# Token stage: ScalarE scales the last level of T for eight slots, TensorE sums in another order without clock products, and GpSimd's last level comes in three pieces

**Trace summary.** One profiled execution on the slowest core, in us unless ns is written; L12 is line 12 of the kernel. 1 busy time (PEld: TensorE's weight loads), 2 busy tenths in 40 slices (PEclk: granted clock), 3 DMA queues, 4 the chain that ended last, 5 costly groups with the idle time before them and its releaser, 6 DMA issues.

```text
span 304.9 us, 8476 instructions; the slowest of 8 cores (304.3 to 304.9 us)
## 1 busy us (share of the span) xinstructions
PE 264.4 (87%) x2481; PEld 236.3 (78%) x2481; DVE 215.6 (71%) x569; ACT 170.6 (56%) x363; POOL 178.9 (59%) x143
## 2 busy tenths in 40 slices
PE   0066789789999999999999999996879999999990
PEld 0065689778989898988888998984769899999960
DVE  4998568889898998989898989898563232233224
ACT  2150467775767676666767676765154455444331
POOL 0789729156565647474746565664602978888710
PEclk9999999999999999999999999999999999999997
DMA  6893037979669667496596455455104866300001
GB/s 130 203 333 122 2 115 147 279 227 185 197 195 169 198 180 199 114 192 186 169 196 185 145 149 166 135 180 152 58 0 124 218 205 189 98 0 3 0 1 70
DMA packets 10253, 44.33 MB, mean 145 GB/s; under 512 B 1760, under 2 KB 2656, under 8 KB 10208
## 3 DMA queue, kind: packets, MB, share of 16 engines
q1 hardware_dynamic: 10208, 43.79, 53.7%
HBM read 43.19 MB, written 0.59 MB: 144 GB/s over the span
## 4 chain that ended last, share of the span: by engine, by line
PE 70%; DVE 15%; issue 7%; ACT 3%; POOL 2%; DMA 1%; DVEq 1%; ACTq 0%; POOLq 0%
PE bank L205 41%; PE bank L1067 21%; PE bank L1117 3%; DVE bank L268 2%; PE bank L1073 2%; DVE cv L706 1%; POOL wlo L887 1%; DVE wolo L652 1%; DVE Z L714 1%; PE bank L1015 1%; DMA tok_par<-in_tokpar 1%; DVE tok_T L273 1%; DVE tok_T L267 1%; ACT acc L260 1%; DVE acc L853 0%
## 5 line engine op out<-in xcount | busy, mean ns | idle before, releaser
L887 POOL TENSOR_TENSOR wlo<-stage,whi 128x1024 fp32r<-128x1024 f32 x49 | 122.8, 2509 | 2.0 <-ACT whi L341 2.0
L205 PE MATMUL bank<-hhi,whi 128*128 128x268 f32 (+1 forms) x260 | 77.6, 299 | 0.4 <-POOL wlo L887 0.3
L205 PE MATMUL bank<-hhi,wlo 128*128 128x268 f32 (+1 forms) x260 | 74.2, 285 | 0.0
L205 PE MATMUL bank<-hlo,whi 128*128 128x268 f32 (+1 forms) x260 | 74.0, 284 | 0.0
L1067 PE MATMUL bank<-wohi,ys 128*128 128x512 f32 x192 | 71.1, 412 | 1.4 <-DVE wolo L654 0.6
L932 POOL TENSOR_TENSOR M<-Z,G 128x256 f32<-128x256 f32 x32 | 23.9, 747 | 68.9 <-DVE Z L714 66.6
L341 ACT ACTIVATE whi<-stage 128x1024 fp32r<-128x1024 f32 x49 | 51.8, 1058 | 12.0 <-DMA stage<-in_w_mix 7.6
L706 DVE SCALAR_TENSOR_TENSOR cv<-bank,par,cv 128x256 f32<-128x256 f32 x96 | 46.4, 484 | 12.2 <-ACT cv L446 3.3
L205 PEld LDWEIGHTS bank<-hhi,whi 128*128 128x128 f32 x260 | 48.9, 188 | 6.2 <-issue 5.2
L205 PEld LDWEIGHTS bank<-hlo,whi 128*128 128x128 f32 x260 | 49.0, 189 | 0.1
L205 PEld LDWEIGHTS bank<-hhi,wlo 128*128 128x128 f32 x260 | 48.8, 188 | 0.0
(11 more groups left out here) (179 smaller groups left out, 482.7 us busy)
## 6 DMA issues: line engine op xcount, KB each, us to landing
stage<-in_w_mix SPq DMA_DIRECT2D x32, 768.0 KB, 5.7
stage<-in_w_ffn SPq DMA_DIRECT2D x16, 768.0 KB, 4.8
DEC<-decay SPq DMA_DIRECT2D x16, 256.0 KB, 7.1
stage<-in_w_bc SPq DMA_DIRECT2D x1, 512.0 KB, 5.7
out<-acc SPq DMA_DIRECT2D x2, 256.0 KB, 2.4
tok_x<-in_x SPq DMA_DIRECT2D x1, 136.0 KB, 2.3
par<-in_par SPq DMA_DIRECT2D x1, 128.0 KB, 5.6
w_dt<-in_w_dt SPq DMA_DIRECT2D x1, 128.0 KB, 8.1
```

What stands on the lines that cost most here:

```text
L205: mm = nc.tensor.matmul(outs, wx[i % WSLOTS][:, wcol], hx(k), start=(k == 0 and nth == 0), stop=(k == KE - 1 and nth == 2))
L887: tt(wlo[i % WSLOTS][:], stage[i % STAGES][:, 0:2 * E], whi[i % WSLOTS][:].bitcast(F32), ALU.subtract).then_inc(wt["lo"], 1)
```

**Starting point.**

| What | Value |
| --- | --- |
| Median of three runs | 306.27 us |
| Profiled execution | 306.39 us |
| Span of its slowest core (core 2) | 304.9 us |
| TensorE busy in the span | 264.4 us (87%) |
| VectorE, ScalarE, GpSimd busy | 215.6, 170.6, 178.9 us |
| Granted TensorE clock, 18 to 60 us | 1.00 |
| TensorE busy, 28 to 30 us, clock products included | 2.00 of 2.00 us |
| Clock products between groups of sums (L960) | 16 records at 27.64, 2.05 us |
| ScalarE copy or function of 128x64 (L370) | 0.24 us |
| ScalarE idle ahead of the first copy to Y (L382) | 10.0 us |
| GpSimd's last addition on T (L273) | 28.50, 0.73 us |
| Transposes (L994) and step products (L1015) in the chain that ended last | 0.82 and 2.58 us |

**Computes.**

```python
dtA = A * dt[:, None]
Ct = B[None] * C / (1.0 - dtA / 2) * dt[:, None]
dA = (1.0 + dtA / 2) / (1.0 - dtA / 2)
dA_log = jnp.log(dA)
l = jnp.arange(L, dtype=jnp.float32)
V = jnp.exp(dA_log[:, :, None] * l)
K = 2.0 * jnp.einsum('chn,hnl->chl', Ct, V).real
...
h = _L0_tok_ref(x, ..., 512)
h = _layernorm(h + _L0_attn_ref(h, ...), axis=-1)
h = _layernorm(h + _L0_ffn_ref(h, ...), axis=-1)
```

**Change tried.** ScalarE takes over the last level of T for slots 0 to 7. It does not add the cross terms: it writes the real-scaled half into T and the two cross products into `cross` (a part of the GpSimd scratch that slots 0 to 7 do not use there), and TensorE adds them in PSUM with 16 more products per group. VectorE makes a negated copy of the imaginary power, `neg`, and its remaining levels run in a new order. The products on the identity ahead of the fifth group are gone. The order of the groups in part 0 becomes 8-11, 0-3, 22-25, 26-29, 4-7, 30-33. GpSimd finishes its last level in three pieces of four slots in place of pieces of four and eight.

```diff
--- before.py
+++ after.py
@@ -51,10 +51,11 @@
 PARTS = ((0, 48), (48, 64), (64, TT))
 OWN = 22
 SPLIT = 12
-PIECES = ((0, 8), (8, SPLIT), (SPLIT, 16), (16, OWN))
-POOL_PIECES = ((OWN, 26), (26, TI))
-POOL_WAIT = 16
-SLOTS = tuple(range(SPLIT)) + tuple(range(OWN, TI)) + tuple(range(SPLIT, OWN))
+SHARE = 8
+PIECES = ((SHARE, SPLIT), (SPLIT, 16), (16, OWN))
+POOL_PIECES = ((OWN, 26), (26, 30), (30, TI))
+SLOTS = (tuple(range(SHARE, SPLIT)) + tuple(range(4)) + tuple(range(OWN, 30)) + tuple(range(4, SHARE))
+         + tuple(range(30, TI)) + tuple(range(SPLIT, OWN)))
 
 
 WCOLS = 3 * E
@@ -124,6 +125,7 @@
             V = tb("tok_V", [P, 2, TI, LB])
             T = tb("tok_T", [P, 2, TI, AC])
             tmp_t = tb("tok_tmp_t", [P, 2, TI * AC // 2])
+            neg = tb("tok_neg", [P, SHARE])
             Y = tb("tok_Y", [P, (MAIN_GROUPS + 1) * P])
         DEC = sb("DEC", [P, NJ, 2 * CP * CHUNK])
         cv = sb("cv", [P, 2, NB, CHUNK])
@@ -181,7 +183,7 @@
         pgate = ph
         pup = [bank[:, 5, 0:TOK], bank[:, 2, 0:TOK]]
 
-        t = sems("tok_", "x par exp dv pw v0 t0 pool T TP mm Y tr X2 hi lo")
+        t = sems("tok_", "x par exp dv pw v0 t0 pool base T TP TA mm Y tr X2 hi lo")
         c = sems("const_", "ident par bpar msk A bias w_dt eye ones eps eT0")
         s_stage = [sem(f"stage{i}") for i in range(STAGES)]
         s_dec = [sem(f"dec{i}") for i in range(len(DEC_PARTS))]
@@ -271,6 +273,8 @@
             re, im = z[:, 0, lo:hi, n:2 * n], z[:, 1, lo:hi, n:2 * n]
             put(tt(re, re, of[:, 1], ALU.subtract if sign > 0 else ALU.add))
             last(tt(im, im, of[:, 0], ALU.add if sign > 0 else ALU.subtract))
+
+        cross = tmp_t[:].rearrange("p k (i n) -> p k i n", n=AC // 2)[:, :, 0:SHARE]
 
         def part_of(tmp, n, lo, hi):
 
@@ -372,6 +376,12 @@
             nc.scalar.activation(one[:, 0, 1:, :], one[:, 0, 0:1, :].to_broadcast([P, 2 * CP - 1, CHUNK]), ACT.Copy).then_inc(g["eye"], 1)
             act.wait_ge(g["eye"], 1)
             nc.scalar.activation(one[:, 1], one[:, 0], ACT.Copy).then_inc(g["eye"], 1)
+            act.wait_ge(t["base"], 1)
+            for i in range(SHARE):
+                re, im = pw[:, POW - 1, 0, i:i + 1], pw[:, POW - 1, 1, i:i + 1]
+                nc.scalar.activation(T[:, :, i, AC // 2:], T[:, :, i, 0:AC // 2], ACT.Copy, scale=re).then_inc(t["TA"], 1)
+                nc.scalar.activation(cross[:, 0, i], T[:, 0, i, 0:AC // 2], ACT.Copy, scale=neg[:, i:i + 1]).then_inc(t["TA"], 1)
+                nc.scalar.activation(cross[:, 1, i], T[:, 1, i, 0:AC // 2], ACT.Copy, scale=im).then_inc(t["TA"], 1)
             for part, (lo, hi) in enumerate(PARTS):
 
                 act.wait_ge(t["mm"], part + 1)
@@ -609,28 +619,29 @@
 
             piece_done = lambda ins: ins.then_inc(t["T"], 1)
             dve.wait_ge(t["dv"], turned_out)
-            for lev, (lo, hi) in enumerate(PIECES[0:2]):
-                dve.wait_ge(t["dv"], level)
-                apart_own(T, POW - 1, AC // 2, lo, hi)
-                product = chain[0]
+            dve.wait_ge(t["dv"], level)
+            ts(neg[:], own_pow[POW - 2][:, 1, 0:SHARE], -1.0, None, ALU.mult).then_inc(t["base"], 1)
+            lo, hi = PIECES[0]
+            apart_own(T, POW - 1, AC // 2, lo, hi)
+            product = chain[0]
+            apart_own(T, VPOW, NB, SPLIT, OWN)
+            level = chain[0]
+            dve.wait_ge(t["dv"], product)
+            join_own(piece_done, T, AC // 2, lo, hi, -1)
+            dve.wait_ge(t["dv"], level)
+            join_own(put, T, NB, SPLIT, OWN, -1)
+            for lev in (1, 2):
+                dve.wait_ge(t["dv"], chain[0])
                 apart_own(T, VPOW + lev, NB * 2 ** lev, SPLIT, OWN)
-                level = chain[0]
-                dve.wait_ge(t["dv"], product)
-                join_own(piece_done, T, AC // 2, lo, hi, -1)
-                dve.wait_ge(t["dv"], level)
+                dve.wait_ge(t["dv"], chain[0])
                 join_own(put, T, NB * 2 ** lev, SPLIT, OWN, -1)
-                level = chain[0]
-            dve.wait_ge(t["dv"], level)
-            apart_own(T, POW - 2, AC // 4, SPLIT, OWN)
             dve.wait_ge(t["dv"], chain[0])
-            join_own(put, T, AC // 4, SPLIT, OWN, -1)
-            dve.wait_ge(t["dv"], chain[0])
-            for lo, hi in PIECES[2:]:
+            for lo, hi in PIECES[1:]:
                 apart_own(T, POW - 1, AC // 2, lo, hi)
             dve.wait_ge(t["dv"], chain[0] - 2)
+            join_own(piece_done, T, AC // 2, *PIECES[1], -1)
+            dve.wait_ge(t["dv"], chain[0] - 1)
             join_own(piece_done, T, AC // 2, *PIECES[2], -1)
-            dve.wait_ge(t["dv"], chain[0] - 1)
-            join_own(piece_done, T, AC // 2, *PIECES[3], -1)
 
             def turn(part):
                 dve.wait_ge(t["tr"], part + 1)
@@ -964,13 +975,13 @@
                 lo, hi = PARTS[part]
                 for first in range(lo // 2, hi // 2, 4):
 
-                    if first == POOL_WAIT:
-                        hold_clock(WARM - 2, 0)
                     slots = SLOTS[first:min(first + 4, hi // 2)]
                     for ready, pieces in ((t["T"], PIECES), (t["TP"], POOL_PIECES)):
                         needed = [i for i, (low, high) in enumerate(pieces) if any(low <= slot < high for slot in slots)]
                         if needed:
                             pe.wait_ge(ready, needed[-1] + 1)
+                    if max(slots) < SHARE:
+                        pe.wait_ge(t["TA"], 3 * (max(slots) + 1))
                     if part == 1 and first == lo // 2:
 
                         pe.wait_ge(t["T"], len(PIECES))
@@ -983,6 +994,16 @@
                                 mm = nc.tensor.matmul(dst, V[rows, r, slot, :],
                                                       T[rows, r, slot, :].rearrange("p (h l n) -> p l h n", l=A_LO, n=NB),
                                                       start=(r == 0), stop=(r == 1), skip_group_check=True)
+                    if max(slots) < SHARE:
+
+                        for r in range(2):
+                            for q, slot in enumerate(slots):
+                                for s_ in range(2):
+                                    rows = slice(64 * s_, 64 * s_ + 64)
+                                    dst = ps[part][32 * q:32 * q + 32, s_, at:at + AC].rearrange("p (l h n) -> p l h n", l=A_LO, n=NB)
+                                    mm = nc.tensor.matmul(dst[:, :, A_HI // 2:], V[rows, 1 - r, slot, :],
+                                                          cross[rows, r, slot].rearrange("p (h l n) -> p l h n", l=A_LO, n=NB),
+                                                          start=False, stop=(r == 1), skip_group_check=True)
                 mm.then_inc(t["mm"], 1)
 
             def turn_sums(part):
```

**Effect.** Change in run time: +0.65%.

The changed kernel takes 308.15 us, the median of seven runs (307.82 to 308.85), against 306.1 us before, now the median of seven runs too: a ratio of 1.0065, 95% interval 1.0051 to 1.0079. It is slower by 2.05 us where 1.2 us of gain was forecast.

A forecast was written before the change was run, and what follows sets the result against it. The token stage was taken as bound by VectorE, with TensorE waiting for its last piece of T. Net 1.86 - 0.1 - 0.5, about 1.2 us gained, gave 305.0 us, range 303.9 to 306.9.

The forecast's parts named there:

- VectorE's share: VectorE, last level of T, slots 0 to 7: 1.86 us removed, 0.1 and 0.5 taken off, net about 1.2.
- a level without other work between product and join: On VectorE, one more level without filler between multiply and add: idle time put at 0.5 us.
- the other engines should keep up: Token stage: GpSimd's pieces end at 29.9 us, ScalarE's copies before 28.7, their extra products lie in TensorE's idle time.
- the way to slower: Before the final sums granted clock falls to 1.2 GHz; sums, transposes, step products double, 4.2 us more, 309.3 us; slower 0.18.
- Everything later starts from there: Transposes, X2, step products and mixer follow T's last piece, so VectorE's gain moves the end by nearly as much.
- slack: GpSimd's low weight parts start 0.7 us later, which was claimed to be harmless because of room behind them.

**Why the prediction was wrong.**

**What was forecast.** VectorE does less, its last piece of T lands about 1.2 us sooner, the other engines keep up, and the mixer starts from there. Measured: 308.15 us against 306.1, ratio 1.0065 (1.0051 to 1.0079).

**VectorE's share was right in kind and too small.** The last level for eight slots left VectorE, and its last piece ended at 29.74 us against 31.75, 2.0 us sooner. The term that was mis-sized is the one for a level without other work between product and join: 0.5 us had been taken off, from one gap of 0.47 us before; the two such places after start 0.10 and 0.11 us behind the end of the product.

**The step that failed: "the other engines should keep up".** It put TensorE's added products in its idle time, by their busy time. Their cost was their place in TensorE's code, and this is the main cause of the measured outcome: TensorE had to wait for code in the middle of the last sums, and without that wait the change loses nothing. It stopped for 2.09 us (core 2; 1.8 to 2.7 us on all), waiting for no engine, until 1.3 us after a 16 KB instruction load had landed. On the slowest core the transposes start 2.06 us later than before (on the eight cores 0.5 to 2.1). Wherever TensorE stops like this in these sums, in the kernel before, in the changed one and in both with work added, it is behind record 442, 698 or 954 of its stream, whatever work stands there. From the end of the first, shorter stop to the end of the second pass 4.3 us (29.26 to 33.56), and TensorE ran through the 256 records between in 1.9 us. The change adds 128 records of cross products and takes away 32 of clock products, and so moves record 698 from the step products, where the kernel before lost next to nothing, into the sums on the path. Moving the code alone shows it from both sides. With 44 tiny products in TensorE's idle start the changed kernel took 312.97 us against 312.78 of the kernel before in the same job: the loss is gone. With 19 of them the kernel before itself became slower, 314.59 against 312.78 (1.0034 to 1.0086). With the cross products left out, and so 128 records fewer, the changed kernel took 312.53.

The Trainium skill, on the page "Runtime: NRT & Kernel Launch", section "Instruction fetch mechanics", says that code is refilled in blocks of 256 instructions and that crossing a block is "mostly hidden". The 256 agrees with the distance of the stops here; "mostly hidden" does not, by the 2.09 us measured where TensorE runs many short products.

**The clock was named as the way to slower, and it came, but without the stop it cost nothing.** Without the clock products the granted clock fell to 0.50 (1.2 GHz) from about 30 to 43 us on core 2. The six transposes took 1.54 us against 0.87; the step products, which were to double as well, took 2.63 against 2.57. From the start of the transposes to the product of `v_a` core 2 needed 10.65 us and core 6, at 1.00 through the transposes, 9.50; so where the clock fell it cost about 1.15 us on top of the stop, on core 2 nearly as much as the 1.28 us by which its transposes were late. But with the clock products back the kernel still took 307.38 us against 306.2 in that job (1.0016 to 1.0045; in the execution profiled the clock held on seven cores and fell on the slowest), and with the cross products left out and the clock at 0.50 from 32 to 38 us it lost nothing. How much of the 2.05 us each of the two holds stays open. The runs do not part them cleanly, as the clock can also fall behind a stop: in the kernel before with the code moved by 19 tiny products, five cores fell to 0.50 behind the stop and three did not, where in the first job, unmoved, all eight had 1.00. Nor does a late product of `v_a` reach the end in full: from there on the changed kernel needs 261.8 to 262.2 us on its eight cores and the kernel before 262.5 to 262.8. Why stays open.

**"Everything later starts from there" also failed.** Where no stop, or one of only 0.78 us, lay in the sums, transposes began 1.0 to 1.4 us sooner on core 2, and the end moved by -0.25 to +0.19 us, which are without an interval. Times on core 2, in us, from the timelines; the last three rows are from a second job, set against 312.78 us there, whose granted clock differs only from about 234 us on:

| Kernel | T complete on VectorE | transposes | step products | product of `v_a` | time against before |
| --- | --- | --- | --- | --- | --- |
| before | 31.75 | 32.67 | 35.12 | 42.07 | |
| changed | 29.74 | 33.95 | 37.39 | 44.60 | +2.05 |
| changed, code moved by 44 tiny products | 29.42 | 31.25 | 33.81 | 41.99 | +0.19 |
| changed, no cross products | 29.62 | 31.71 | 35.13 | 42.15 | -0.25 |
| before, code moved by 19 tiny products | 31.30 | 33.42 | 36.87 | 43.49 | +1.81 |

The gain is lost in one subtraction, `hlo<-X,hhi`, ahead of the step chain on VectorE. By the tile's view of core 2 (minimum, median and maximum duration in ns of its three parts, first and last start in us), first before:

```profile
L645 DVE TENSOR_TENSOR hlo<-X,hhi x3: 203/599/1467, 36.4 to 38.9; 128x768 fp32r<-128x768 f32 x1, 128x256 fp32r<-128x256 f32 x1, 128x48 fp32r<-128x48 f32 x1
```

and in the changed kernel with its code moved by 44 tiny products:

```profile
L656 DVE TENSOR_TENSOR hlo<-X,hhi x3: 201/581/2873, 34.9 to 38.8; 128x768 fp32r<-128x768 f32 x1, 128x256 fp32r<-128x256 f32 x1, 128x48 fp32r<-128x48 f32 x1
```

The same 128x768 subtraction takes 1.47 us after GpSimd has ended, and 2.87 us when it starts at 34.91 while GpSimd works on its three low weight parts, from 29.47 for 7.01 us, until 36.48: it is longer by 1.41 us for an overlap of 1.57. The other cores agree: on the fifteen cores where it overlaps GpSimd in this trace and in the one without the cross products, by 0.6 to 1.6 us, it ends 1.25 to 1.30 us after GpSimd, whenever it started. GpSimd's three parts follow its last piece of T without a break and end at 36.2 us before and at 36.5 here, so the subtraction is not done sooner than before, however early its inputs are. The forecast had looked at these parts only for their own readers, and called it slack. The Trainium skill, on the page "SBUF — State Buffer", section "Who interferes with whom", says that a VectorE instruction with two inputs in SBUF contends with a GpSimd instruction that reads SBUF; the 2.87 us against 1.47 agree. That it is this overlap was read from the traces, over these cores; no run moved the weight parts.

**What to carry to other kernels.**

Short products are not free because the engine is idle: where TensorE runs through hundreds of small instructions in a few microseconds, count its records between the stops marked "issue" and see on which side of the path the next one falls, before adding any. A stop at the same record on every core, which moves in the work when instructions are added in idle time far ahead of it, was code loading here. And work moved off an engine only shows at the end if nothing that ends when it did before, here GpSimd's 7 us of weight parts, holds up a later step of the same chain.

**What was not expected of the hardware.**

- 76 records of TensorE work in idle time, long before the first sums, make the kernel before, otherwise unchanged, slower by 1.8 us (312.78 to 314.59).
- A satisfied wait on TensorE took 0.107 us; 176 of them delayed the first clock products from about 18 to 20.7 us.
- The step products (32 products of 64 columns) took 2.63 us at a granted clock of 0.50 and 2.57 at 1.00, while the transposes went from 0.87 to 1.54.
- In the second job the granted clock was 0.81 in the feed-forward stage, for core 2 of the kernel before with its code moved:

```profile
240.00:300.00 60.00, 60.00 (x382) 56.82 (x382) 13.68 (x24) 25.76 (x48) 41.85 (x24) 0.81 0.25 81
```

The Trainium skill, on the page "TensorE: Matmul & The Clock Gate", section "Seeing it yourself", tells of a limiter at 13/16 of the clock once three cores of a die run dense products. The 0.81 agrees with it; in the first job the changed kernel ran the same stage on all eight cores at 1.00.
